# A fused attention and mixture-of-experts block: values products moved behind unit 1's scores, histories copied by transfers, block numbers read one at a time

**Trace summary.** The page is one execution under the profiler, slowest core; times in us unless marked ns, Lnnn a source line. Parts: engine busy times, 40 slices in busy tenths (PEclk is TensorE's granted clock), DMA queues, the critical chain, the costliest instruction groups (busy, mean ns, idle before and its releaser), DMA issues. The chain is left out here.

```text
span 2342.1 us, 49292 instructions
## 1 busy us (share of the span) xinstructions
PE 1886.9 (81%) x15678; PEld 1369.2 (58%) x15678; DVE 1286.6 (55%) x5015; ACT 1061.7 (45%) x2733; POOL 1405.5 (60%) x1959
## 2 busy tenths in 40 slices
PE   0788989898989889899989888898987089999910
PEld 0557575666656575757666565756665067777710
DVE  0445554546464555546464655556463356767657
ACT  0444544444444445444444445454442045555546
POOL 2565574757565756657575756657573345666667
PEclk9887888888888888888898989889898589999965
DMA  6110101011110201010110201010111844444368
GB/s 133 41 40 6 45 28 41 28 41 39 31 48 26 63 20 49 24 45 29 41 42 27 68 17 52 24 45 29 40 38 42 265 125 131 137 137 137 115 194 259
DMA packets 145950, 160.58 MB, mean 69 GB/s; under 512 B 24160, under 2 KB 135456, under 8 KB 145440
## 3 DMA queue, kind: packets, MB, share of 16 engines
q1 hardware_dynamic: 131872, 119.60, 17.9%
q0 software_dynamic: 13824, 37.84, 4.4%
HBM read 80.94 MB, written 57.49 MB: 59 GB/s over the span
## 5 line engine op out<-in xcount | busy, mean ns | idle before, releaser
L1009 DVE CUSTOM_DVE_ANT_0 sbias<-s_ps,near,negmf 128x128 f32<-128x128 f32 x1024 | 288.2, 347 | 382.1 <-PE s_ps L458 378.1
L682 ACT COPY pT<-t_ps 128x512 f32<-128x512 f32 x256 | 148.8, 581 | 461.9 <-PE t_ps L467 452.8
L675 ACT ACTIVATE prob<-sbias,negm 128x128 f32<-128x128 f32 x1024 | 325.5, 393 | 17.9 <-DVE negm L1009 17.4
L506 PE MATMUL lin<-w_f,hT 128*128 128x256 f32 x1024 | 275.4, 430 | 29.8 <-DVE xx L1061 29.7
L506 PEld LDWEIGHTS lin<-w_f,hT 128*128 128x128 f32 x1024 | 216.6, 217 | 68.2 <-DVE xx L1061 32.9
L479 PE MATMUL o_ps<-v,pT 128*64 128x17 f32 x4096 | 194.3, 231 | 69.5 <-ACT pT L682 61.4
L833 POOL TENSOR_TENSOR prod<-qf,kT 128x256 f32<-128x256 f32 x330 | 238.0, 754 | 13.8 <-ACT qm L651 13.8
L479 PEld LDWEIGHTS o_ps<-v,pT 128*64 128x64 f32 x4096 | 170.4, 164 | 126.8 <-ACT pT L682 80.0
L467 PE MATMUL t_ps<-cst,prob 128*128 128x128 f32 x1024 | 199.2, 335 | 42.9 <-ACT prob L675 42.8
L401 PE MATMUL lin<-xn2T,w_f 128*128 128x512 f32 x512 | 229.6, 599 | 0.0
L859 POOL TENSOR_TENSOR facc<-facc,fprod 128x256 f32<-128x256 f32 x256 | 186.4, 728 | 20.1
(11 more groups left out here) (165 smaller groups left out, 3556.5 us busy)
## 6 DMA issues: line engine op xcount, KB each, us to landing
xe<-slot_rows SPq DMA_DIRECT2D x144, 128.5 KB, 2.1
crows<-expert_rows SPq DMA_DIRECT2D x32, 512.0 KB, 5.5
v<-v SPq DMA_DIRECT2D x136, 68.0 KB, 2.0
x_in<-in_L_attn_x SPq DMA_DIRECT2D x68, 128.0 KB, 2.3
x_res<-in_L_attn_x SPq DMA_DIRECT2D x64, 128.0 KB, 3.1
y_rows<-y SPq DMA_DIRECT2D x64, 128.0 KB, 1.7
ew<-in_L_ffn_W SPq DMA_DIRECT2D x8, 1024.0 KB, 17.3
held<-y_rows SPq DMA_DIRECT2D x64, 128.0 KB
```

What stands on the lines that cost most here:

```text
L506: mm = pe.matmul(lin_bank(i, "f2", u)[:, 0:D], hT[:, m, u * P:u * P + P], w_f2[:, m], start=(m == 0), stop=(m == FF_TILES - 1))
L675: ins = act.activation(prob[:, r, k], sbias[:, r, k], ACT.Exp, bias=negm[:, u % 2, h:h + 1], scale=-1.0)
L1009: dve.tensor_tensor_reduce(sbias[:, r, k], s_ps[m % 2][:, k * P:k * P + P], bias[:, h], 1.0, negmf[:, u % 2, h:h + 1], ALU.add, ALU.min, n ...
```

**Starting point.**

| | before |
|---|---|
| time, median of 3 | 2330.71 us (2323.83 to 2336.44) |
| the profiled execution | 2344.04 us, its span 2342.1 us, mean granted PE clock 0.873 |
| PE busy | 1886.9 us (81%) |
| PE weight loads | 1369.2 us (58%) |
| DVE busy | 1286.6 us (55%) |
| ACT busy | 1061.7 us (45%) |
| POOL busy | 1405.5 us (60%) |

**Computes.**

```python
OFFSETS = tuple(sorted(set(range(0, 33)) | {48, 64, 96, 128, 192, 256, 384}))
xn = _ln(x, ln1_g, ln1_b)
qkv = xn @ qkv_w + qkv_b
scores = jnp.stack([jnp.einsum('bhnd,bhnd->bhn', q, _shift(k, delta, n)) for delta in OFFSETS], axis=-1) * scale
scores = scores + pos_bias.T[None, :, None, :]
scores = jnp.where(mask[None, None], -jnp.inf, scores)
alpha = jax.nn.softmax(scores, axis=-1)
for i, delta in enumerate(OFFSETS):
    out = out + alpha[..., i, None] * _shift(v, delta, n)
gate = jax.nn.sigmoid(xn @ gate_w + gate_b)
x = x + (flat * gate @ out_w + out_b)
x = x + (jax.nn.gelu(_ln(x, ln2_g, ln2_b) @ fc1_w + fc1_b, approximate=False) @ fc2_w + fc2_b)
...
x = _layernorm(x_in + x)
topk_w, topk_idx = jax.lax.top_k(softmax(x_flat @ Wr + br), 2)
h = gelu(_layernorm(jnp.einsum('nc,ech->neh', x_flat, W1) + b1, g1, be1))
expert_out = jnp.einsum('neh,eho->neo', h, W2) + b2
out = _layernorm(x + (the two chosen rows of expert_out, weighted by topk_w))
```

**Change tried.** The scores of unit 0 of the next pass are issued at the end of the pass, ahead of the last turn. The values products of tiles 2 and 3 (`vg` 2, 3) leave the end of the pass and stand behind the scores of unit 1 of the next one. The history copies leave DVE and become three kinds of transfer by SP. DVE's evictions of `f2` and `ap` move ahead of the score minima (`biased`), their statistics stay behind. The last pass no longer computes a next group. In the expert phase each block's number is read by itself, one step before its first use.

```diff
         def one(i):
 
-            pe.wait_ge(S["k_ready"], i * KC + KC)
-            pe.wait_ge(S["q_ready"], i * KC + KC)
-            scores(i, 0)
             for m in range(4):
                 if fed(i):
                     first_product(i, i - 1, m)
...
             for n in range(1, UNITS):
                 scores(i, n)
+                if n == 1:
+                    values_gate(i, 2)
                 turn(i, 2 * n - 2)
...
                 weigh(i, 2 * n - 2)
-                if 2 <= n < 2 + NT and fed(i):
+                if n == 1:
+                    values_gate(i, 3)
+                if n in (2, 3) and fed(i):
                     second_product(i, i - 1, n - 2)
+                if n in (5, 6) and fed(i):
+                    second_product(i, i - 1, n - 3)
+                if n == 7 and more(i):
+                    input_turn(i, i + 1, 1)
...
+                if n == 6 and more(i):
+                    input_turn(i, i + 1, 0)
             turn(i, QUADS - 2)
-            input_turn(i, i + 1, 0)
             turn(i, QUADS - 1)
-            input_turn(i, i + 1, 1)
...
             second_turn(i, 0)
+            if more(i):
+                far_turn(i, i + 1, 0)
+                pe.wait_ge(S["k_ready"], i * KC + 2 * KC)
+                pe.wait_ge(S["q_ready"], i * KC + 2 * KC)
+                scores(i + 1, 0)
             second_turn(i, 1)
-            values_gate(i, 3)
-            far_turn(i, i + 1, 0)
```

```diff
+        def keep_history(i):
+
+            sp.wait_ge(S["prod_ready"], i * NT + NT)
+            sp.wait_ge(S["s_full"], PRIMED + i * UNITS + 2)
+            sp.dma_start(kT[:, :, 0:HIST], kT[:, :, GT:GT + HIST]).then_inc(S["kh_loaded"], 16)
+            sp.wait_ge(S["facc_ready"], PRIMED + i * NT + NT - 1)
+            sp.wait_ge(S["pv_done"], PRIMED + i * QUADS + NT)
+            sp.wait_ge(S["vs_loaded"][NT - 1], i * 64 + 64)
+            for dst, src in ((v[:, 0:HT], v[:, NT:NT + HT]), (v64[:, 0], v64[:, NT]),
+                             (v64[0:CORNER, 1], v64[0:CORNER, NT + 1])):
+                sp.dma_start(dst, src).then_inc(S["vh_loaded"], 16)
```

```diff
             for n in range(UNITS):
+                if n in (3, 4) and fed(i):
+                    both_residuals(i, i - 1, n - 3)
+                if n in (5, 7):
+                    residual(i, n // 2 - 2)
+                if n in (6, 7) and fed(i):
+                    both_residuals(i, i - 1, n - 4)
                 biased(i, 2 * n)
                 biased(i, 2 * n + 1)
...
-            dve.wait_ge(S["prod_ready"], i * NT + NT)
-            dve.tensor_copy(kT[:, :, 0:HIST], kT[:, :, GT:GT + HIST]).then_inc(S["hist_done"], 1)
...
-            dve.tensor_copy(v[:, 0:HT], v[:, NT:NT + HT]).then_inc(S["hist_done"], 1)
-            dve.tensor_copy(v64[:, 0], v64[:, NT]).then_inc(S["hist_done"], 1)
-            dve.tensor_copy(v64[0:CORNER, 1], v64[0:CORNER, NT + 1]).then_inc(S["hist_done"], 1)
```

```diff
-    def steps(eng, body, table, lags, behind=OUT):
-
-        for start in range(0, BLOCKS + behind, GROUP):
-            n = min(GROUP, BLOCKS + behind - start)
-            e = look_up(eng, table, lags, start, n)
-            for s in range(start, start + n):
-                body(s, s % RING, e)
+    def steps(eng, body, table, lag, behind=OUT):
+
+        number = {}
+        for s in range(BLOCKS + behind):
+            if 0 <= s - lag + 1 < BLOCKS and s - lag + 1 not in number:
+                number[s - lag + 1] = look_up(eng, table, s - lag + 1)
+            if 0 <= s - lag < BLOCKS and s - lag not in number:
+                number[s - lag] = look_up(eng, table, s - lag)
+            body(s, s % RING, number)
```

More of the change, by code:

```diff
@@ L104 @@
 BANKS = 3
-HEAD = [("xT", 0), ("xT", 1), ("q", 0), ("q", 1), ("k", 0), ("k", 1)] + [("vg", u) for u in range(NT)]
-HEAD += [("fs", 0), ("far", 0)]
+PRO, EPI = "ahead of the passes", "behind the passes"
+HEAD = [("xT", 0), ("xT", 1), ("q", 0), ("q", 1), ("k", 0), ("k", 1), ("vg", 0), ("vg", 1), ("fs", 0), ("far", 0)]
 BODY = [("f1", 0), ("f1", 1), ("f1", 2), ("f1", 3), ("fs", 1), ("f1", 4), ("f1", 5), ("f1", 6), ("far", 1), ("f1", 7)]
[L108 to L113, removed]
+BODY += [("vg", 2), ("vg", 3), ("f2", 0), ("count", 0), ("fs", 2), ("f2", 1), ("far", 2), ("oT", 0), ("ap", 0), ("fs", 3)]
+BODY += [("f2", 2), ("far", 3), ("oT", 1), ("f2", 3), ("ap", 1), ("xT", 0), ("xT", 1), ("yT", 0), ("q", 0), ("oT", 2)]
+BODY += [("rt", 0), ("q", 1), ("k", 0), ("ap", 2), ("yT", 1), ("k", 1), ("oT", 3), ("vg", 0), ("rt", 1), ("ap", 3)]
+BODY += [("vg", 1), ("fs", 0), ("nT", 0), ("far", 0), ("nT", 1)]
 TAIL = [("f1", m) for m in range(FF_TILES)] + [("count", 0)] + [("f2", u) for u in range(NT)]
 TAIL += [("yT", 0), ("rt", 0), ("yT", 1), ("rt", 1), ("count", 1)]
[L116 to L137, removed]
 def fed(i):
@@ L147, in routing, with more, uses, lin_use @@
     return i >= 2
+def more(i):
+    return i + 1 < ITER
+AHEAD = [("xT", 0), ("xT", 1), ("q", 0), ("q", 1), ("k", 0), ("k", 1), ("vg", 0), ("vg", 1), ("fs", 0), ("far", 0)]
+def uses(i):
+    return [use for use in BODY if (fed(i) or use[0] not in ("f1", "f2", "yT", "rt"))
+            and (routing(i) or use[0] != "count") and (more(i) or use not in AHEAD)]
+ORDERS = {PRO: HEAD, **{i: uses(i) for i in range(ITER)}, EPI: TAIL}
+STARTS = dict(zip(ORDERS, itertools.accumulate([0] + [len(order) for order in ORDERS.values()])))
+def lin_use(i, name, n):
+    at = STARTS[i] + ORDERS[i].index((name, n))
+    return at % BANKS, at // BANKS
+def passes(eng, body):
+    for i in range(ITER):
+        body(i)
 def token_phase(nc, ctx, a, sems, kept, y_dram, x_dram, rep_dram, xs_rows):
@@ L303, in load_tokens, with shift_values @@
                          ).then_inc(S["x_loaded"][u], 16)
-        def shift_values(j):
-            for u in range(NT):
+        def shift_values(j, tiles):
+            for u in tiles:
                 sp.wait_ge(S["v_ready"], j * NT + (u + 1))
@@ L356, in _ @@
                 sp.dma_start(t[b * HALF:b * HALF + HALF], shifted).then_inc(S["near_loaded"], 16)
-        shift_values(0)
-        def one(i):
-            for u in range(NT):
-                sp.wait_ge(S["xn_ready"], i * NT + (u + 1))
-                load_tokens(i + 1, u)
+        shift_values(0, (0, 1))
+        def keep_history(i):
[8 more added lines that the diff above has]
+                sp.dma_start(dst, src).then_inc(S["vh_loaded"], 16)
+        def one(i):
+            if more(i):
+                for u in range(NT):
+                    sp.wait_ge(S["xn_ready"], i * NT + (u + 1))
+                    load_tokens(i + 1, u)
+            shift_values(i, (2, 3))
             for u in range(NT):
@@ L372, in one @@
             sp.dma_start(xs_rows[bass.ds((i + E * REGION) * P, P), 0:D], zero[:]).then_inc(S["xs_zeroed"], 16)
+            if more(i):
+                keep_history(i)
             if fed(i):
                 store_rows(i - 1)
-            shift_values(i + 1)
+            if more(i):
+                sp.wait_ge(S["vh_loaded"], i * 48 + 48)
+                shift_values(i + 1, (0, 1))
         passes(sp, one)
@@ L451, in scores @@
                 pe.wait_ge(S["negm_ready"], i * (4 * QUADS) + 8 * n)
+            elif fed(i):
+                pe.wait_ge(S["negm_ready"], i * (4 * QUADS))
+                pe.wait_ge(S["kh_loaded"], 16 * i)
             for k in range(4):
@@ L474, in weigh @@
                 pe.wait_ge(S["oc_ready"], cnt(i, NT, u))
+                if u == 0 and fed(i):
+                    pe.wait_ge(S["vh_loaded"], 48 * i)
             pe.wait_ge(S["pT_ready"], PRIMED + i * QUADS + (m + 1))
@@ L540, in _ @@
                 channels(PRO, 0, name, m)
-        for u in range(NT):
+        pe.wait_ge(S["k_ready"], KC)
+        pe.wait_ge(S["q_ready"], KC)
+        for u in range(2):
             values_gate(PRO, u)
@@ L548, in _ @@
         pe.wait_ge(S["bq4_ready"], 2)
+        scores(0, 0)
         def one(i):
-            pe.wait_ge(S["k_ready"], i * KC + KC)
-            pe.wait_ge(S["q_ready"], i * KC + KC)
-            scores(i, 0)
             for m in range(4):
@@ L575, in one @@
                 weigh(i, 2 * n - 2)
-                if 2 <= n < 2 + NT and fed(i):
+                if n == 1:
+                    values_gate(i, 3)
+                if n in (2, 3) and fed(i):
                     second_product(i, i - 1, n - 2)
+                if n in (5, 6) and fed(i):
+                    second_product(i, i - 1, n - 3)
+                if n == 7 and more(i):
+                    input_turn(i, i + 1, 1)
+                if n == 7 and fed(i):
+                    y_turn(i, i - 1, 0)
                 weigh(i, 2 * n - 1)
@@ L582, in one @@
                     out_proj(i, n // 2 - 2)
-                if n == 7 and fed(i):
-                    y_turn(i, i - 1, 0)
+                if n == 6 and more(i):
+                    input_turn(i, i + 1, 0)
             turn(i, QUADS - 2)
-            input_turn(i, i + 1, 0)
             turn(i, QUADS - 1)
-            input_turn(i, i + 1, 1)
```

(124 more changed lines are left out.)

60 lines of the change are left out of this document (30 added, 30 removed).

**Forecast.** PE was taken to set the time in the token phase. Gains of 69 us (passes), 12 (last pass) and 15 (expert phase) sum to 96, stretched to about 105 for earlier input turns: 2225 us, between 2160 and 2300.

**After the run.** The edit saved 4.0% of the run time.

The changed kernel takes 2241.05 us (median of 4 runs, 2233.55 to 2248.14), the kernel before 2330.31 us in the runs beside it. The ratio is 0.9599, with a 95% interval of 0.9565 to 0.9632: about 89 us less.

What follows compares the result with a forecast made beforehand.

Steps and rivals of the forecast that it cites:

- The place behind unit 1's scores: Token passes: values products of tiles 2 and 3 fill PE's 2.48 us wait for `prob`; at most 9.3 us a pass.
- The sum for a pass: Token passes: 2.5 us of waiting plus 3.4 of clock less 1.3 at the seam, 4.6 us, times 15 is 69 us.
- a new wait at the seam: Pass end: second turn is PE's last work before feed-forward products that need it evicted; costs 1.3 us a pass.
- taking half of the clock: Behind unit 1's scores: of up to 6.8 us slow-clock loss a pass, 3.4 us counted as regained.
- the input turns: Token phase: they come earlier, so the forecast gain goes slightly further, from 96 to about 105 us.
- the expert phase: PE stands 24.5 us in 14 waits for its own issue at group borders; single reads should save 15 us net.
- The strongest rival: Expert phase: fixed price near 2.0 us per read, 144 reads cost up to 288 us, kernel about 2500 us; slower overall: 0.09.
- What was counted as nothing: History copies and early evictions take work off DVE's list, which is not the limit; counted as 0 us.
- The last pass without a next group: Last token pass: drops the products of a group that isn't needed, about 12 us.

**Why the prediction held, and where it did not.**

The main cause of the 89 us is that two kinds of wait of PE were filled or hidden: the one for `prob` behind the scores of unit 1 of each pass, and those for the block numbers in the expert phase. Put back alone, the values products of tiles 2 and 3 at the end of the pass cost 45 us (2286.0 against 2241.1 us), and the block numbers read eight at a time cost 39 us (2280.3 us).

**The place behind unit 1's scores.** The prediction said that PE stood there for 2.48 us for ACT's first `prob`, that its clock was then half for a while, and that the values products would fill this. All three showed. The longest wait for `prob` went from 2.5 to 0.6 us, and the granted clock of the 20 us behind it from 0.50 and 0.89 to 1.00. Moving the products back brought back 2.48 us and 0.50. Against that kernel the changed one has only 6.8 us less idle time of PE in the passes but 38.2 us less busy time for the same matmuls: the gain of the move is the clock's. A useless product put into the same wait, in the kernel with the values products moved back, took the time from 2286.0 to 2273.7 us though it added 32 us of matmuls, and the half clock behind unit 1's scores fell from 13.7 us a pass to 6.8 or 10.2; so it is PE's standing still that lowers the clock here, and filling it raises the clock whatever the work. The Trainium skill, in "TensorE: Matmul & The Clock Gate", under "A second HAM failure mode", tells of a bf16 kernel cycling through PSUM banks whose short idle spells between groups of matmuls made the clock swing between its two levels, which lowered the throughput between the bursts. This case's traces agree at this place: in each of the last 15 passes before, the clock went to the half level for 10.2 or 13.7 us behind the wait of 2.48 us.

**The sum for a pass.** Predicted were 4.6 us a pass, 69 us: 2.5 us of wait, half of 6.8 us of clock, less 1.3 us for a new wait at the seam between two passes. The passes gained 61.2 us, 4.1 each. The new wait is 17.4 us in 15 passes, 1.2 each, as predicted. The wait for `prob` gave 1.8 us each, not 2.5, since 0.57 and 0.51 us remain. The clock was forecast to give back 51 us of full-speed work; the half level went from 389 to 297 us, worth 46.

That taking half of the clock came out is luck. The reasons given were a shorter wait that may remain and the wait at the seam. But at the place itself nearly all came back: the half level behind unit 1's scores went from 201 to 3 us in the last 15 passes, worth 99 us of full-speed work. The prediction held this to be the only place of a pass where PE stands and the clock falls. It isn't, as two windows of the trace before show (time, length, busy time of PE, PEld, DVE, ACT and POOL, clock, DMA, GB/s):

```profile
980.00:990.00 10.00, 5.59 (x93) 4.67 (x94) 5.88 (x27) 5.71 (x17) 8.99 (x13) 0.87 0.20 67
...
1090.00:1100.00 10.00, 9.29 (x90) 8.45 (x83) 7.66 (x29) 5.17 (x15) 8.97 (x14) 0.50 0.08 27
```

PE is busy for 5.59 of 10 us in the first and has a clock of 0.50 in the second; outside the place behind unit 1's scores the last 15 passes had another 157 us of half clock. There the change made it worse, 242 us. In the middle of a pass the clock now falls behind a wait of 1.70 us for `pT` at unit 4, which has lost its feed-forward product to unit 6 (3 us of half clock before, 137 after). No run put that product back alone, so its price isn't shown. At the end of the pass PE waits 19.2 us in all for DVE's `xnT`, ahead of the queries (6.1 before), and behind a 2.10 us wait of this kind four matmuls took 3.78 instead of 1.98 us.

**The step that failed: the input turns.** The prediction took 9 us more off its sum because they come earlier. Nothing shows such a gain: they are turned earlier, but their eviction stands behind other work on DVE, and the wait for it grew by 13 us. No run undid this step alone. Without these 9 us the forecast would have been 2235 us, against 2241 us measured.

**The term that was mis-sized: the expert phase.** 15 us were forecast, 24.5 us of waits less 9.5 us for what single reads would still cost. Measured are 35.6 us between the traces and 39 us by the kernel with group reads. The window used held only 14 of the 17 waits (30 us); the single reads cost PE nothing that shows (it is busy for 299.35 of 300 us); and PE's busy time fell by 5.4 us, from 325.8 to 320.5 us, since the clock falls behind such waits too. The strongest rival, a fixed price near 2 us for each read, would have made the phase some 260 us longer, and there is no trace of it. The Trainium skill, in "Advanced Engine Details and Errata", section "Sequencer and Instruction Queues", says that an engine's sequencer puts engine instructions into a queue and carries out control instructions itself, and that further engine instructions can be read and queued meanwhile. The traces fit that: one read between blocks of 2.17 us hides behind queued matmuls, a dozen in a row do not. Which share of a read is fixed isn't shown by any run.

**What was counted as nothing.** The early evictions are worth nothing that shows: 2242.9 us without them, with an interval of 14 us to either side. For the histories by transfers neither a gain nor a cost is shown: with DVE's copies the kernel took 2231.6 us, 9 us less, but in the traces the passes from the third on take 1331 us with either, and the first pass, where they differ, varied by 6 us between two kernels whose passes are the same. The scores of unit 0 ahead of the last turn, which the prediction didn't price, are worth 15 us (2256.3 us without), since they fill PE's wait for DVE's `xn`. The last pass without a next group was forecast at 12 us, and the stretch behind the last scores is 10.8 us shorter; that rests on the two traces, as no run undid it.

So the nearness of 2225 to 2241 us is partly errors that cancel: the expert phase gave over 20 us more than its term, the passes 8 us less, and the input turns show none of their 9. The single parts need not sum to 89 us: several of them act on the same clock.

**What to carry to other kernels.**

A wait of 1 to 3 us in a busy stretch of PE can cost more than its length: look at the granted clock of the 10 to 15 us behind it, and put matmuls there that need nothing from the engine waited for. Before products are moved, look at the waits that they cover where they stand: here the clock won at one place was in part lost again in the middle of the pass. Compare PE's busy time for equal work as well as its idle time, since a gain in clock shows only in the first. Read run-time numbers one at a time and a step ahead rather than in rows; and don't take a large total in the list of waits for a price before its removal has moved the time. A few us between two kernels can come from the first pass of one execution: compare the passes in which the pipeline is full.

**What the runs showed of the hardware.**

- At one point of a pass the clock went with how long PE stood. 3.0 us in two waits (2.48 and 0.52) led to windows at 0.73, 0.50 and 0.50, with 13.7 us at the half level in each of the last 15 passes; 2.0 us in three waits (0.57, 0.51 and 0.88) to 0.89, 0.50 and 0.59, with 6.8 or 10.2 us; and 1.1 us in two (0.57 and 0.51) to 1.00, with none in 14 of the 15. This is no safe length elsewhere: in the middle of the pass a single wait of 1.70 us led to 6.8 us and more.
- Useless matmuls need not cost time: with 32 us of them in a wait the kernel took 2273.7 us, without them 2286.0 us.
- 144 single reads of a number into PE's registers cost it no visible time, and reading about a dozen in a row had stopped it for up to 2.0 us.
